# Attention's row sums from a column of ones in the aggregating product

**Trace summary.** One profiled execution on the slowest core, in us unless ns is written; L12 is line 12 of the kernel. 1 busy time (PEld: TensorE's weight loads), 2 busy tenths in 40 slices (PEclk: granted clock), 3 DMA queues, 4 the chain that ended last, 5 costly groups with the idle time before them and its releaser, 6 DMA issues.

```text
span 2036.4 us, 26803 instructions
## 1 busy us (share of the span) xinstructions
PE 1862.3 (91%) x9132; PEld 1445.7 (71%) x9132; DVE 1686.8 (83%) x2376; ACT 1386.1 (68%) x1292; POOL 0.9 (0%) x8
## 2 busy tenths in 40 slices
PE   7989988688872999999999999999999999999997
PEld 3555554455652999999877777888888887877776
DVE  0788887798988898989678888888888888888997
ACT  1645554555546999999967777777777777776664
POOL 0000000000000000000000000000000000000000
PEclk9999999799985999999999999999999999999998
DMA  9855565477760555555578989999999999999993
GB/s 393 308 211 205 189 225 194 181 259 253 268 227 1 186 187 168 182 185 170 182 266 331 331 330 330 339 341 341 344 346 344 344 346 346 343 340 345 349 343 138
DMA packets 75801, 545.29 MB, mean 268 GB/s; under 512 B 8544, under 2 KB 8544, under 8 KB 9824
## 3 DMA queue, kind: packets, MB, share of 16 engines
q1 hardware_dynamic: 75744, 544.51, 73.3%
HBM read 542.38 MB, written 2.10 MB: 267 GB/s over the span
## 4 chain that ended last, share of the span: by engine, by line
PE 54%; DVE 20%; ACT 14%; issue 11%; DMA 1%; DVEq 0%; SPq 0%; ACTq 0%
PE acc L374 45%; PE epi L374 6%; ACT ring L698 4%; DVE t L892 4%; ACT work L727 4%; ACT mask L709 3%; DVE adj_lo L892 3%; DVE sc L892 2%; PE epi L553 2%; DVE sc L895 2%; ACT adj_hi L788 2%; DVE work L892 2%; DVE stats L903 1%; DVE t L895 1%; DMA ring<-in_adj 1%
## 5 line engine op out<-in xcount | busy, mean ns | idle before, releaser
L892 DVE TENSOR_TENSOR adj_lo<-ring,adj_hi 128x2048 fp32r<-128x2048 f32 x383 | 872.4, 2290 | 175.8 <-ACT adj_hi L788 173.4
L788 ACT ACTIVATE adj_hi<-ring 128x2048 fp32r<-128x2048 f32 x383 | 729.9, 1912 | 98.3 <-PE acc L374 97.1
L374 PE MATMUL acc<-adj_hi,value_hi 128*128 128x512 f32 x1280 | 535.1, 418 | 4.8 <-DVE adj_lo L892 4.8
L374 PE MATMUL acc<-adj_lo,value_hi 128*128 128x512 f32 x1280 | 500.7, 391 | 0.0
L374 PE MATMUL acc<-adj_hi,value_lo 128*128 128x512 f32 x1280 | 500.7, 391 | 0.0
L374 PE MATMUL acc<-x_gru,work 128*128 128x128 f32 x2048 | 278.5, 280 | 18.8 <-ACT work L727 18.0
L374 PEld LDWEIGHTS acc<-adj_hi,value_hi 128*128 128x128 f32 x1280 | 241.2, 188 | 71.6 <-issue 24.6
L374 PEld LDWEIGHTS acc<-adj_lo,value_hi 128*128 128x128 f32 x1280 | 241.2, 188 | 66.2 <-issue 19.0
L374 PEld LDWEIGHTS acc<-adj_hi,value_lo 128*128 128x128 f32 x1280 | 240.9, 188 | 51.2
L374 PEld LDWEIGHTS acc<-x_gru,work 128*128 128x128 f32 x2048 | 249.8, 193 | 33.4 <-ACT work L727 32.5
L892 DVE TENSOR_TENSOR ring<-ring,xT 128x4096 f32<-128x4096 f32 x32 | 141.6, 4425 | 31.9 <-ACT mask L709 29.5
(11 more groups left out here) (139 smaller groups left out, 1718.3 us busy)
## 6 DMA issues: line engine op xcount, KB each, us to landing
ring<-in_adj SPq DMA_DIRECT2D x448, 1024.0 KB, 4.8
ring<-in_adj_rows SPq DMA_DIRECT2D x64, 1024.0 KB, 5.1
xT<-in_x_feats SPq DMA_DIRECT2D x1, 2048.0 KB, 25.7
out<-x_gru SPq DMA_DIRECT2D x8, 256.0 KB, 5.3
x_in<-in_x_nodes SPq DMA_DIRECT2D x1, 1792.0 KB, 9.9
w<-in_weights SPq DMA_DIRECT2D x1, 1024.0 KB, 13.1
x_in<-in_x_nodes SPq DMA_DIRECT2D x1, 256.0 KB, 4.1
brow<-in_rows SPq DMA_DIRECT2D x1, 256.0 KB, 13.9
```

The costliest lines, as they stand in the source:

```text
L374: return nc.tensor.matmul(o, lhsT, rhs, start=start, stop=stop)
L788: nc.scalar.activation(adj_hi[hi_buffer(p, c)][:, :, :], ring[:, c, :, :], ACT.Copy).then_inc(hi_ready, 1)
L892: return v.tensor_tensor(o, a, b, op)
```

**Starting point.**

| What | Value |
|---|---|
| time, median of 3 (lowest, highest) | 2040.24 us (2036.99, 2040.85) |
| the profiled execution's own time | 2038.2 us |
| its span | 2036.4 us |
| TensorE busy | 1862.3 us (91%) |
| VectorE busy | 1686.8 us (83%) |
| ScalarE busy | 1386.1 us (68%) |
| store of a block's result, issue to landing | 5.3 us |

**Reference program.**

```python
s = (emb @ H_v)[:, 0]
mask = adj != 0.0
logits = jnp.where(mask, adj * s[None, :], NEG_INF)
alpha = jax.nn.softmax(logits, axis=1)
alpha = jnp.where(mask, alpha, 0.0)
return alpha @ emb
...
x = _layernorm(x + _L0_gnn_ref(...), axis=-1)   # GRU
x = _layernorm(x + _L1_gnn_ref(...), axis=-1)   # hyperbolic
x = _layernorm(x + _L2_gnn_ref(...), axis=-1)   # attention
x = _layernorm(x + _L3_gnn_ref(...), axis=-1)   # three rounds of an MLP
```

**Modification.** The exponential's accumulator output is taken away. The nodes' tensor `x_gru` gets rows of 129 elements, the last of which is 1.0, so the aggregating product has 129 columns and its last one is the row sum. Three row tiles of 129 columns fit into the accumulator's bank of 512, and the fourth goes to a bank of `epi` that the pass doesn't use otherwise. `result`, from which the output is stored, is the same tensor with the new row step of 516 bytes.

```diff
-        x_gru, x_gru_at = sb_at("x_gru", TILES, F)
+        x_ones, x_gru_at = sb_at("x_gru", TILES, F + 1)
+        x_gru = x_ones[:, :, 0:F]
...
-        half_sum = sb("half_sum", 2, 2, QT)
...
+        def mixed_sum(bank, k):
+
+            at = k * (F + 1)
+            return acc[:, bank, at:at + F + 1] if k < QT - 1 else epi[:, 4 + bank, 0:F + 1]
...
+            nc.gpsimd.memset(x_ones[:, :, F:F + 1], 1.0).then_inc(consts_ready, 1)
...
-                        last = mm(acc[:, bank, k * P:(k + 1) * P],
-                                  turned[g % TURN_BUFS][:, q * P:(q + 1) * P],
-                                  x_hyper[:, j, :], start=j == 0, stop=j == TILES - 1)
+                        last = mm(mixed_sum(bank, k), turned[g % TURN_BUFS][:, q * P:(q + 1) * P],
+                                  x_ones[:, j, :], start=j == 0, stop=j == TILES - 1)
...
-                nc.scalar.activation(half, half, ACT.Exp, bias=minus_max[:, b % 2, k:k + 1],
-                                     accum_out=half_sum[:, b % 2, h, k:k + 1])\
-                    .then_inc(probs_ready, 1)
+                nc.scalar.activation(half, half, ACT.Exp,
+                                     bias=minus_max[:, b % 2, k:k + 1]).then_inc(probs_ready, 1)
...
-                then(tt(total, half_sum[:, b % 2, 0, :], half_sum[:, b % 2, 1, :], ALU.add))
...
-                then(v.reciprocal(total, total))
+                sums = acc[:, b % 2, 0:(QT - 1) * (F + 1)].rearrange("p (k f) -> p k f", k=QT - 1)
+                v.reciprocal(total[:, 0:QT - 1], sums[:, :, F])
+                then(v.reciprocal(total[:, QT - 1:QT], epi[:, 4 + b % 2, F:F + 1]))
...
-                    last = stt(mixed[:, q, :], acc[:, b % 2, q * P:(q + 1) * P], total[:, q:q + 1],
+                    last = stt(mixed[:, q, :], mixed_sum(b % 2, q)[:, 0:F], total[:, q:q + 1],
```

More of the change, by code:

```diff
@@ L601, in _ @@
                     pe.wait_ge(params_loaded, 48)
-                    pe.wait_ge(consts_ready, 3)
+                    pe.wait_ge(consts_ready, 4)
                     pe.wait_ge(feats_loaded, 16)
@@ L659, in gru @@
                 act.wait_ge(ln_out, b + 1)
-                nc.scalar.activation(x_gru[:, bass.ds(b * QT, QT), :].rearrange("p q f -> p (q f)"),
-                                     t[4][:, :], ACT.Copy)
+                nc.scalar.activation(x_gru[:, bass.ds(b * QT, QT), :],
+                                     t[4].rearrange("p (q f) -> p q f", q=QT), ACT.Copy)
                 lift_small(lifting, 5, ACT.Ln)
```

**Outcome.** Run time stayed within half a per cent, up by 0.2%.

The changed kernel took 2042.93 us (median of 20 executions, 2038.82 to 2048.82), the kernel before 2039.95 us (2036.99 to 2042.51). The ratio is 1.002, with a 95% interval of 1.0011 to 1.0029: slower by about 0.2%, just outside the forecast range, and on the other side.

A forecast was written before the change was run, and what follows sets the result against it. In attention, TensorE and ScalarE were taken as nearly balanced, ScalarE setting the pace in three row tiles of four. Gains of 5.4 us less 0.7 added, some 4.7 us, gave 2035.5 us, between 2031 and 2042.

The forecast's parts named there:

- The accumulator's read truly costs only about 0.09 to 0.10 us: ScalarE in the attention pass: each 0.23 us read overlaps its neighbours; 64 reads removed at 0.095 us, 6.1 us in all.
- Some 5 us gained in attention: Attention pass: 48 removed reads on the path give 4.6 us, half of the fourth tile's perhaps 0.8 us.
- the sum: Whole kernel: 5.4 us gained from removed reads less 0.7 us added, some 4.7 us gained.
- The wide product costs next to nothing: Aggregating product's added column: 0.007 us a group, 1.8 us over 256 groups, of which about 0.4 us counts.
- The rival in which an odd width or row step makes it dearer by a fifth: Attention products 0.18 us dearer a group, TensorE sets the pace, time near 2065 us; chance of slower 0.14.
- The last store costs 0.3 us: End of the kernel: the output store reads rows with gaps, perhaps 0.3 us more.

**Why the prediction was wrong.**

The main cause of the measured outcome is placement. The edit itself does what it was forecast to do: with its two side effects undone, the kernel takes 2034.85 us, 0.9972 (0.9962 to 0.9983) of the kernel before. As written it takes 2042.93 us against 2039.95, because the gain in attention is eaten by 3.8 us in the MLP rounds, from tensors that moved by 128 bytes, and by stalls of TensorE where its loop over attention blocks turns back. One stall costs the attention pass 4.5 us, two cost it 9.9 us. The forecast was 2035.5 us: of the 7.4 us that it fell short, 3.8 are the MLP's, and the rest, about 3.6, is what the stalls would have to cost in the median execution, which was not traced.

- **"The accumulator's read truly costs only about 0.09 to 0.10 us": right.** The copies behind an exponential start 1.89 us after it, where it was 1.99 (medians 1.894 and 1.986 over the pass). Reading the cost from start to start, and not from the read's own 0.23 us, was the step that made this term good.
- **"Some 5 us gained in attention": right.** With the stalls taken away, the attention pass takes 373.9 us (TensorE's code moved by 144 instructions), 373.8 us (loop written out) and 373.5 us (code moved, and the tensors shifted by 2048 bytes) against 378.5 before: 4.6 to 5.0 us, where the sum had 5.4 less 0.4.
- **"The wide product costs next to nothing": right.** Where the records of the aggregating product follow each other unbroken, they start 112.2 ns apart on average instead of 111.7, which is 0.004 us for a group of four products (eight records) where the sum had 0.007. With the accumulators taken away alone, and so with 128 columns, the pass took 383.7 us with two stalls; with 129 columns it took 383.8 us with two stalls. The rival in which an odd width or row step makes it dearer by a fifth did not come.
- **"The last store costs 0.3 us": of no account.** It lands in 5.5 us instead of 5.3, and from the last products to the end both kernels take 9.8 us.
- **What failed is the sum's silence on placement.** The sum, 5.4 us gained less 0.7, listed operations added and removed, and took every other duration over from the trace of before: the MLP's products and TensorE's way around its loop stood at nothing, without a reason. Two costs were missing.
- **First, the addresses.** The nodes' tensor grew by 32 elements, so the tensors behind it moved by 128 bytes, operands of the MLP's products (the adjacency's high part and the nodes' low part) among them. Padding of 128 bytes alone in the kernel before brought the MLP part from 993.4 to 997.2 us, with the median of its first product type at 393 ns instead of 389. A shift of 2048 bytes in place of 128 brought it back to 993.4. All five profiled kernels with the 128-byte shift have 997.2, all four without it 993.4. Whole executions of the padded kernel had a median of 2045.85 us, more than the 3.8 us explain; what the rest was is open.
- **Second, the turn of the loop.** TensorE's loop over two attention blocks comes to 1638 instructions as compiled, 1536 of them weight loads, products and transposes, and the trace shows code arriving in loads of 16 KB. The loop runs three times and so turns back twice. In the kernel before nothing was loaded from 777.5 to 982 us, so the loop stayed in place, and the next load came at 983.3 us, right as the loop was left. The turn thus lies next to the point that asks for that load. In the changed kernel two loads came at each turn, at 793 and 890 us, TensorE stood for 3.67 and 3.69 us, and the loop was loaded anew. Behind these gaps the granted clock was at 0.50 for 3.4 and 6.8 us, so the 7.4 us of gaps came to 9.9 us of pass (383.8 against 373.9).

The Trainium skill's page "Runtime: NRT & Kernel Launch", in the section "Instruction fetch mechanics", gives TensorE 128 KiB for instructions, filled in blocks of 16 KiB or 256 instructions, and says that a taken branch whose target isn't in the current window of two pages waits for a fetch. The traces agree on the block, for a load is 16 KB, and on the wait. They differ on the window: the kernel before turned back over more than six blocks without a load, at both turns, so here more than two pages were held. An estimate from the page's figures: the loop spans seven blocks or eight, by where it starts; seven leave room for one more of the eight that fit, eight do not. It fits the two placements that were tried on purpose, lost with 48 instructions put ahead and kept with 144, but which blocks were held at a turn was not seen in any trace.

- **The runs that bear on this.** 48 TensorE instructions put ahead of attention in the kernel before, and nothing else, gave stalls at both turns and 2052.99 us. 144 put ahead in the changed kernel took the stalls away and gave 2038.04 us. In both nothing else was changed. With the loop written out there is no turn, and no stall either.
- **Why the same TensorE program stalls after the change and not before** is a matter of timing at that edge: the kernel before with nothing but the accumulators taken away has both stalls (2042.14 us, gaps of 7.5 us in all), though its TensorE program is the old one. The changed kernel with 62 idle ScalarE instructions at its start stalled at one turn of two in the execution that was traced. Which event at the turn decides it stays open; no trace shows the sequencer.
- **How the sum closes.** Without stalls the change is worth -4.6 + 3.8 = -0.8 us; measured without them, by the 144 instructions, it was 0.9992 (0.9983 to 1.0001). The profiled execution of the changed kernel has two stalls, its pass of 383.8 us being 9.9 above 373.9, and it took 2047.88 us. The median of 2042.93 lies between, so it may be that other executions had one stall or none; they were not traced. Two medians are above what the traces explain: 2047.16 us with the 62 ScalarE instructions and 2045.85 us with the padding alone.

**What to carry to other kernels.**

When a change resizes a tensor or makes an engine faster, compare the stretches that it does not touch as well: a difference that sits in every one of them, at full clock and without a wait, may be a matter of addresses, and one pad in the old kernel tests it. Where a looped engine stands still on "issue" at the turn of its loop, look at the instruction loads in that window; moving the code by some dozens of instructions or writing the loop out tests whether placement is the cause. Then look at the granted clock behind the gap, for the gap's length is not its whole cost. Judge an idea only once both are held equal, or a gain of 0.28% reads as a loss of 0.2%.

**What the hardware showed that was not expected.**

- A TensorE loop of some 1600 instructions is kept without any load in one placement; with the same loop 48 instructions further on, two turns cost 14.5 us (393.0 us for the pass against 378.5), 11.2 us of it gaps.
- Loads in sequence are free: with the loop written out, 18 loads of 16 KB in 280 us left no gap.
- A gap of 3.7 us of TensorE, with the granted clock at 1.00 (2.4 GHz) up to it, was followed by 3.4 or 6.8 us at 0.50 (1.2 GHz), so that two gaps of 7.4 us together made the pass 9.9 us longer.
- Where the MLP's 128x512 float32 operands start matters to TensorE at the scale of 128 bytes: 997.2 us against 993.4 for the same 3840 products and their neighbours, 0.4%. The median of the products that read the adjacency's high part and the nodes' high part rose from 389 to 393 ns; which operand it is was not tried apart.
